# GpSimd forms three of the products with C in each of five chunks; the expert stage keeps expert numbers in registers

## The diff under test

In chunks 2 to 6 VectorE leaves out the products of states 5, 7 and 8, which it formed at the ends of steps 6, 8 and 9; GpSimd forms them after its own products with B of steps 7, 9 and 10. For this the rows of C go to DRAM with those of B, and three of them (5, 7, 8) are spread over the partitions by DMA, in every chunk, into a new tile `cc`. Behind a step whose product GpSimd has, GpSimd's own product with B waits for the scan that last read its buffer, and not for a product with C. The room for `cc` is that of the shared expert's weights, which are now loaded in the expert stage, and waited for only after the tiles. There TensorE's register with an expert's number, loaded for the gate and up weights, also serves for the down weights.

```diff
+POOL_C = (6, 8, 9)
+C_ROWS = [s - 1 for s in POOL_C]
+def pool_has_c(s, when):
+    return all(when) and s in POOL_C
...
-        self.sgu = sb("sgu", [P, 2, KD, 2 * EI])
-        self.sd = sb("sd", [P, 2, D])
...
-        brow = scr[0:NST, 1, :]
+        cc = sb("cc", [P, len(C_ROWS), CH])
+        brow = scr[0:2 * NST, 1, :]
...
                     sp.dma_start(bb[:, n, :], b_dram[qpar, n].partition_broadcast(P)).then_inc(bb_landed[n], 16)
+                    if n in C_ROWS:
+                        wait(sp, hc_done, SW * (q - 1) + n + 1)
+                        sp.dma_start(cc[:, C_ROWS.index(n), :], b_dram[qpar, NST + n].partition_broadcast(P)
+                                     ).then_inc(cc_landed[C_ROWS.index(n)], 16)
...
-                    act.activation(brow[:], px[0:NST, b, :], ACT.Copy).then_inc(brow_done, 1)
+                    act.activation(brow[:], px[0:2 * NST, b, :], ACT.Copy).then_inc(brow_done, 1)
...
-            def times_b(c, s):
+            def times_b(c, s, own=False):
...
                     pool.wait_ge(scan_done, MH)
+                elif own:
+                    pool.wait_ge(scan_done, MH * (SW * c + s - 1))
                 else:
                     wait(pool, hc_done, SW * c + s - 2)
...
+            def pool_times_c(c, s):
+                pool.wait_ge(cb_full, SW * c + s + 1)
+                pool.wait_ge(cc_landed[C_ROWS.index(s)], 16 * (c + 1))
+                pool.wait_ge(scan_done, MH * (SW * c + s + 1))
+                pool.wait_ge(hc_done, SW * c + s)
+                pool.tensor_tensor(hc[:, s % 2], h[:, s % HR],
+                                   cc[:, C_ROWS.index(s), :].unsqueeze(1).to_broadcast([P, MH, CH]),
+                                   ALU.mult).then_inc(hc_done, 1)
...
-                    times_b(c, s)
+                    times_b(c, s, pool_has_c(s - 2, when))
+                    if pool_has_c(s - 1, when):
+                        pool_times_c(c, s - 2)
...
+                    if pool_has_c(s, when):
+                        continue
+                    if pool_has_c(s - 1, when):
+                        ve.wait_ge(hc_done, SW * c + s - 1)
                     if s > 0:
                         times_c(c, s - 1)
...
-                    e = expert_of(mybir.EngineType.PE, i - 1) if r == 0 else ahead[0]
+                    e = expert_of(mybir.EngineType.PE, i - 1) if r == 0 else kept[r - 1]
...
-                    e_down = expert_of(mybir.EngineType.PE, i - 3)
+                    e_down = expert_of(mybir.EngineType.PE, i - 3) if r < 3 else kept[r - 3]
                 if valid(i, 0):
-                    ahead[:] = [expert_of(mybir.EngineType.PE, i)]
+                    kept[r] = expert_of(mybir.EngineType.PE, i)
```

More of the change, by code:

```diff
@@ L583, in mamba @@
         bb = sb("bb", [P, NST, CH])
-        brow = scr[0:NST, 1, :]
+        cc = sb("cc", [P, len(C_ROWS), CH])
+        brow = scr[0:2 * NST, 1, :]
         bc3 = sb("bc3", [4 * BC, 2, CH], BF16)
         bcr = scr[0:4 * BC, 0, :]
-        b_dram = nc.dram_tensor("b_rows", (2, NST, CH), F32, kind="Internal").ap()
+        b_dram = nc.dram_tensor("b_rows", (2, 2 * NST, CH), F32, kind="Internal").ap()
         carry = sb("carry", [P, NST, KI])
@@ L599, in mamba @@
         bb_landed = [sem(f"bb_landed{i}") for i in range(NST)]
+        cc_landed = [sem(f"cc_landed{n}") for n in C_ROWS]
         prep = sem("prep_act")
@@ L706, in _ @@
                 sp.dma_start(after.wgu[:, e:e + 4], A["guT"][:, e:e + 4]).then_inc(after.s_gu, 16)
-            sp.dma_start(after.sgu[:], A["sguT"].rearrange("h (k p) n -> p h k n", p=P)).then_inc(after.s_shared, 16)
-            sp.dma_start(after.sd[:], A["sdT"].rearrange("h p n -> p h n")).then_inc(after.s_shared, 16)
             after.store_rows(sp, NCH - 2, 0)
@@ L1118, in experts @@
         g, gT, x1T, px, ident = after.g, after.gT, after.x1T, after.px, after.ident
-        wgu, sgu, sd = after.wgu, after.sgu, after.sd
+        wgu = after.wgu
+        sgu = sb("sgu", [P, HALVES, KD, 2 * EI])
+        sd = sb("sd", [P, HALVES, D])
         wd = sb("wd", [P, E, D])
@@ L1258, in _ @@
             after.store_rows(sp, last_q, last_par)
+            sp.dma_start(sgu[:], A["sguT"].rearrange("h (k p) n -> p h k n", p=P)).then_inc(after.s_shared, 16)
+            sp.dma_start(sd[:], A["sdT"].rearrange("h p n -> p h n")).then_inc(after.s_shared, 16)
             sp.wait_ge(tab_back, 1)
@@ L1307, in _ @@
                 pe.wait_ge(after.px_free[v], last_use(("TOTAL", 1) if v else ("RK", 0)) + 1)
-            pe.wait_ge(after.s_shared, 16 * 2)
             def transposed(c):
@@ L1345, in _ @@
             pe.wait_ge(tab_back, 1)
-            ahead = []
+            kept = {}
             def step(i, r):
@@ L1390, in _ @@
             pe.wait_ge(y_done, NTILE)
+            pe.wait_ge(after.s_shared, 16 * 2)
             transposed(0)
```

## The computation

```python
# x: (4096, 256); D_INNER 512, D_STATE 16
x_in, z = split(x @ W_in.T)
u   = silu(causal_conv4(x_in) + b_conv)
dt  = softplus(u @ W_dt.T + b_dt);  B = u @ W_B.T;  C = u @ W_C.T;  A = -exp(A_log)
for i in range(L):                        # per channel d and state n
    h = exp(dt[i] * A) * h + dt[i] * B[i] * u[i]
    y[i] = sum_n h[:, n] * C[i, n]
x = layernorm(x + (y * silu(z)) @ W_out.T)
# experts: E 32, top 6 of softmax(x @ router.T) + bias, weights normalised to sum 1
out = sum over the 6 experts e of w_e * (silu(x @ gate_e.T) * (x @ up_e.T)) @ down_e.T
x = layernorm(x + out + shared_expert(x))
```

## The kernel as it stood

| what | before |
|---|---|
| time, median of 3 runs (lowest to highest) | 1762.03 us (1761.62 to 1762.45) |
| the profiled execution: its time, its span | 1765.76 us, 1763.4 us |
| VectorE busy over the span | 1476.4 us (84%) |
| TensorE busy over the span | 1293.1 us (73%) |
| GpSimd busy over the span | 1164.7 us (66%) |
| 350 to 1190 us, in the scan: VectorE, GpSimd, TensorE, ScalarE busy | 802.59, 634.59, 549.51, 476.25 of 840 us |
| 1270 to 1590 us, expert tiles: TensorE, VectorE, GpSimd, ScalarE busy | 315.75, 210.70, 186.02, 117.94 of 320 us |
| products with C on VectorE (L1033) | 256 of 1202 ns |
| products with B on GpSimd (L937) | 256 of 2358 ns |

### Profiler output for the unedited kernel

One profiled execution on the slowest core, in us unless ns is written; L12 is line 12 of the kernel. 1 busy time (PEld: TensorE's weight loads), 2 busy tenths in 40 slices (PEclk: granted clock), 3 DMA queues, 4 the chain that ended last, 5 costly groups with the idle time before them and its releaser, 6 DMA issues. The chain is left out here.

```text
span 1763.4 us, 26351 instructions
## 1 busy us (share of the span) xinstructions
PE 1293.1 (73%) x5910; PEld 895.1 (51%) x5911; DVE 1476.4 (84%) x2748; ACT 880.2 (50%) x1750; POOL 1164.7 (66%) x772
## 2 busy tenths in 40 slices
PE   6557666658567567666764857645899999999995
PEld 2334344435434444443543545534677777777553
DVE  3889889999999999999999998994566666666597
ACT  4756656655665656656665554431333333333233
POOL 0746746669858857966985885865566555555664
PEclk9777779779688789868967967766999999999998
DMA  8112002103203302301310330617666555555685
GB/s 270 44 37 74 11 25 70 39 31 115 77 10 100 114 1 77 115 30 42 121 60 12 103 96 8 254 62 260 199 193 186 168 165 170 162 167 167 244 282 190
DMA packets 103886, 200.60 MB, mean 114 GB/s; under 512 B 16496, under 2 KB 63728, under 8 KB 102768
## 3 DMA queue, kind: packets, MB, share of 16 engines
q1 hardware_dynamic: 78544, 129.22, 24.2%
q0 software_dynamic: 21024, 66.09, 9.9%
q10 hardware_dynamic: 4224, 4.19, 0.7%
HBM read 124.74 MB, written 74.71 MB: 113 GB/s over the span
## 5 line engine op out<-in xcount | busy, mean ns | idle before, releaser
L937 POOL TENSOR_TENSOR dbu<-dtu,bb 128x1024 f32<-128x1024 f32 x256 | 603.4, 2358 | 270.7 <-DVE hc L1033 266.3
L1024 DVE TENSOR_TENSOR_SCAN h<-da_ps,carry,dbu 128x512 f32<-128x512 f32 x512 | 627.3, 1266 | 35.3 <-ACT da_ps L861 27.6
L861 ACT ACTIVATE da_ps<-early_room,a_neg 128x512 f32<-128x512 f32 x512 | 348.5, 681 | 327.1 <-DVE h L1024 325.7
L748 PE MATMUL cb_ps<-bc,sel 128*128 128x512 bf16 x256 | 118.5, 463 | 399.6 <-DVE hc L1033 399.4
L759 PE MATMUL y_ps<-identity,hc 128*128 128x128 f32 x2048 | 344.9, 325 | 0.0
L759 PEld LDWEIGHTS y_ps<-identity,hc 128*128 128x128 f32 x2048 | 309.5, 171 | 40.5 <-issue 25.5
L1479 POOL DMA_INDIRECT results<-g,place x224 | 214.8, 959 | 167.9 <-DVE g L1640 112.6
L736 PE MATMUL px<-early_room 128*128 128x512 f32 x576 | 306.0, 662 | 14.3 <-DMA b_conv<-b_conv_d 7.1
L1033 DVE TENSOR_TENSOR hc<-h,cb_ps 128x1024 f32<-128x1024 f32 x256 | 307.7, 1202 | 7.1 <-PE cb_ps L748 3.3
L748 PEld LDWEIGHTS cb_ps<-bc,sel 128*128 128x128 bf16 x256 | 26.3, 103 | 512.0 <-DVE hc L1033 496.0
L1366 PE MATMUL ps<-early_room,gT 128*128 x896 | 233.6, 384 | 1.4 <-issue 1.1
(11 more groups left out here) (193 smaller groups left out, 1573.3 us busy)
## 6 DMA issues: line engine op xcount, KB each, us to landing
xg<-expert_rows SPq DMA_DIRECT2D x224, 160.0 KB
bb<-b_rows SPq DMA_DIRECT2D x128, 256.0 KB, 3.3
early_room<-results SPq DMA_DIRECT2D x32, 768.0 KB, 5.9
early_room<-guT_d SPq DMA_DIRECT2D x8, 1024.0 KB, 12.6
expert_rows<-pads POOLq DMA_DIRECT2D x2, 2560.0 KB, 10.6
early_room<-xT_d SPq DMA_DIRECT2D x8, 512.0 KB, 3.7
xr<-x_d SPq DMA_DIRECT2D x8, 512.0 KB, 5.1
x_rows<-x SPq DMA_DIRECT2D x8, 512.0 KB, 4.1
```

The costliest lines, as they stand in the source:

```text
L748: pe.matmul(cb_ps[:], sel[:, NST + n:NST + n + 1].to_broadcast([4 * BC, P]), bc3[:, par, :], start=True, stop=True).then_inc(cb_full, 1)
L861: act.activation(da_ps[:, m, :], dt[par][:, mt, :], ACT.Exp, scale=a_neg[:, mt, n:n + 1]).then_inc(da_full, 1)
L937: pool.tensor_tensor(dbu[:, s % 2], dtu[:, MH * half:MH * (half + 1), :], bb[:, n, :].unsqueeze(1).to_broadcast([P, MH, CH]), ALU.mult).th ...
L1024: ve.tensor_tensor_scan(h[:, s % HR, m, :], da_ps[:, m, :], dbu[:, s % 2, m, :], carry[:, n, m0 + m:m0 + m + 1], ALU.mult, ALU.add).then_i ...
```

## Forecast, written ahead of the run

VectorE was taken to set the scan's pace: net of the saved products, holds by GpSimd lose about 6 us a chunk, 30 in five, and the tiles give back 2 to 4 us. Forecast 1788 us, 1764 to 1812; slower 0.80.

## Measured

The edit cost 1.4% of the run time.

The kernel takes 1787.22 us with the change (1783.19 to 1788.19, 4 runs), beside 1762.24 us without it (1761.62 to 1764.86, 4 runs): ratio 1.0135, 95% interval 1.0116 to 1.0153. It is 25 us slower. The profiled execution took 1787.81 us, its span is 1786.0 us.

What follows compares the result with a forecast made beforehand.

Steps and rivals of the forecast that it cites:

- That VectorE sets the pace and 15 products are worth 17 us: Scan: VectorE is busy 802.59 of 840 us; removing 15 products at about 1.14 us each saves 17 us.
- That VectorE's operations on SBUF wait for GpSimd's running one, and scans and products reading PSUM don't: Scan: VectorE operations with all operands in SBUF seem held until GpSimd's ends; scans and products reading PSUM run unharmed.
- Step 6 (the routing): Scan, routing: three GpSimd operations back to back, 7 us, hold VectorE's chain; loss 3 to 4 us after the saved 1.14.
- Steps 8 and 9 (convolution and placing): Scan: four GpSimd operations (9.4 us) fall on convolution and PLACE; net loss 0.3 to 5.4 us, say 2.5.
- The tiles: Expert tiles: TensorE busy 315.75 of 320 us, wait before L1380 3.1 us; fewer register loads give 2 to 4 us.
- That the rows of C and the later shared weights move nothing: Scan and expert stage: spreading the rows of C and loading the shared weights later move nothing.

## Looking back

### Why the prediction was right, and where its terms were not

The main cause of the measured outcome: GpSimd's 15 extra operations, and its old ones that now start earlier, run under VectorE's routing, convolution and placing, and each holds such an operation of VectorE until it has ended. That makes the scan 39.2 us longer (last scan at 1228.1 us, 1188.9 before), with 15 products fewer on VectorE. The expert tiles give 18.1 us back. With GpSimd's extra products made for nobody and VectorE keeping its own, the scan still came out 42.9 us longer; with GpSimd's left out and VectorE's cut to one column, it was 16.2 us shorter than before.

- **That VectorE sets the pace and 15 products are worth 17 us.** Right: cutting them to one column, which leaves 0.16 us of each, made the scan 16.2 us shorter.
- **That VectorE's operations on SBUF wait for GpSimd's running one, and scans and products reading PSUM don't.** Right as to the cause. It was read before the change from one pair: 0.83 us, ending just behind GpSimd's product, against 0.28 for the same shape. After it, in one chunk, the addition of the bias in the routing went from 0.29 to 2.31 us, the cast of the chosen experts from 0.23 to 2.25, the product in the placing from 0.29 to 2.24, each ending 0.1 to 0.15 us behind one of GpSimd's operations. The scans took 1.27 us each before and after, VectorE's products with C 1.20. The wording was too wide: a reduction and MAX8, whose one input is in SBUF, were not held. The Trainium skill's "SBUF — State Buffer", section "Who interferes with whom", says the same: an operation of VectorE with two SBUF inputs contends with one of GpSimd that reads SBUF, a cast can where it runs in a mode that takes both ports, and a reduction doesn't. This trace agrees (2.31, 2.25 and 0.26 us), though it doesn't show in which mode the cast ran.
- **Step 6 (the routing), 3 to 4 us lost in a chunk with the saved product already taken off.** Measured 3.37: right in size.
- **Steps 8 and 9 (convolution and placing), 0.3 us a chunk if a run of convolution operations keeps GpSimd out, 5.4 if they alternate, 2.5 taken.** The prediction doesn't work out from its rows how it comes to 0.3 and 5.4. The term was mis-sized by splitting the difference. They alternate, one for one, as long as GpSimd has operations ready: 4.17 + 0.83 = 5.0 us in that chunk. So the scan was forecast 30 us longer, and grew by 39.2.
- **The tiles, 2 to 4 us from fewer register loads.** This term was too small, by a factor of 4.5 to 9: the tiles take 18.1 us less in the changed kernel, and with the register part alone put into the kernel before, the time fell by 18.6 us (1745.42 against 1763.98 us). The step that failed took TensorE's busy time (315.75 of 320 us) and the idle time in front of one transposition (3.1 us) as the bound on what an earlier issue can give. Those are rows of matmuls, whose ends are modelled, and a late start can hide in them (the down product's mean fell from 414 to 390 ns). The rows of the weight loads show it: the idle time in front of them sums to 101.0 us over the tiles before and 82.1 after, and the tiles went from 1.695 to 1.628 us each at the median. A register load holds TensorE's sequencer for 0.30 us. With two in a tile, the instruction that the sequencer runs for the address of the down product's weights ended 0.05 us before their load began (median of 224 tiles); with one, it ended 0.54 us before. So with two the sequencer ran just in time or late, and with one it keeps ahead.
- **That the rows of C and the later shared weights move nothing.** The rows of C: right, with them stored and spread and no product on GpSimd the convolution took 6.35 us, beside 6.47 before the change. The shared weights: behind the last down product the changed kernel takes 1.5 us more, but so did the kernel with the registers alone, so no run puts that on the weights.

That the forecast total, 1788 us, came within 1 us of the measured one is luck: two errors cancelled. The scan lost 9 us more than the sum had, and the tiles gained some 15 more.

What in the 8.4 us a chunk belongs to the products themselves and what to the operations that move forward with them was read from the trace alone. In the chunk described above GpSimd's products with C held the addition of the bias and two convolution operations, about 2 us each; its products with B, and its tap of the convolution, held the cast, the product in the placing and another convolution operation, again about 2 us each. No run took these two apart.

### What to carry to other kernels

Idle time of GpSimd is free only where the engine beside it runs operations that GpSimd doesn't hold: look at what VectorE does in the gap, and compare the ends of its slow operations with the ends of GpSimd's, since the hold shows as busy time and never as a wait. Here GpSimd's gaps were widest (6.56 us) just where VectorE could be held. And where TensorE's matmuls look gapless, look at the idle time in front of its weight loads, and at the time from tile to tile, before taking its sequencer's loads as free.

### What the runs showed of the hardware that was not expected

- VectorE and GpSimd took turns one operation at a time for as long as both had one ready, though VectorE had eight in a row: GpSimd's went from 2.35 to 2.79 us, VectorE's convolution from 0.74 to about 2.8 us (the second starts at 516.73 and ends at 519.55).
- A bfloat16 cast with a single input was held as long as an operation with two inputs (2.25 us, 0.23 alone). With GpSimd's products made for nobody, a 128x24 TENSOR_SCALAR with a single input took 1.41 us (0.18 alone) and ended 0.03 us behind GpSimd's operation. So one input in SBUF is not by itself a sign that an operation runs freely.
- A register load from SBUF on TensorE's queue takes 0.30 us at the median; leaving out 182 of 448 made 224 tiles 18 us shorter, 0.10 us for each load, with almost no idle time in front of TensorE's matmuls before or after; in front of its weight loads 18.9 us went.
